# Gathering a key row and its adjacency column with one indirect DMA, in a graph-attention kernel

### What is the reference?

```python
N, D = 4096, 512            # all f32; adj is 0/1, row i has an edge to m with chance ~ (1+i)**-0.5 * (1+m)**-0.5
q = x @ Wq.T + bq
k = key @ Wk.T + bk
v = value @ Wv.T + bv
scores = einsum('nd,md->nm', q, k) / N ** 0.5
adj_scores = scores * adj
adj_scores = where(abs(adj_scores) < 1e-5, -1e9, adj_scores)
prob = softmax(adj_scores, axis=-1)
y = einsum('nm,md->nd', prob, v) @ Wm.T + bm
out = layernorm(x + y, axis=-1)
```

### Which lines change?

The host lays `adj_cols` and `key` out as one array `key_adj` of (N + 1) * T rows of KA = 640 floats: for every key and every tile the key's 512 floats and, behind them, that tile's 128 adjacency floats. One indirect DMA brings both into `key_adj_g`. The former key gather skipped unused slots by its bounds check; the joint gather reads a row of zeros for them, and the clearing of the key buffer by GpSimd goes. VD goes from 3 to 4. The buffers that the weights borrow move with the new layout.

```diff
+KA = D + P
-VD = 3
-AD = 6
+VD = 4
...
-        key_g = sb("key_g", [P, KD, CH, D])
-        adj_g = sb("adj_g", [P, AD, CH, P])
+        key_adj_g = sb("key_adj_g", [P, KD, CH, KA])
...
             def gather_keys(t):
                 b = t % KD
                 if t in START:
                     pool.wait_ge(index_ready, (START.index(t) + 1) * (2 * CH))
                 if t >= KD:
                     pool.wait_ge(keyT_adjT_ps, t - KD + 1)
                 for c in range(CH):
                     pool.indirect_dma_start(
-                        key_g[:, b, c, :], None, key,
-                        bass.IndirectOffsetOnAxis(index[:, t, c:c + 1], 0),
-                        bounds_check=N - 1, oob_is_err=False,
-                    ).then_inc(key_gathered[b], 16)
+                        key_adj_g[:, b, c, :], None, key_adj,
+                        bass.IndirectOffsetOnAxis(index[:, t, CH + c:CH + c + 1], 0),
+                    ).then_inc(key_adj_gathered[b], 16)
...
-            def gather_adj(t):
-                b = t % AD
-                if t >= AD:
-                    pool.wait_ge(keyT_adjT_ps, t - AD + 1)
-                for c in range(CH):
-                    pool.indirect_dma_start(
-                        adj_g[:, b, c, :], None, adj_cols,
-                        bass.IndirectOffsetOnAxis(index[:, t, CH + c:CH + c + 1], 0),
-                    ).then_inc(adj_gathered[b], 16)
...
-            nc.gpsimd.memset(key_flat, 0.0).then_inc(gather_zeroed, 1)
...
             def adj_transposes(t):
-                pe.wait_ge(adj_gathered[t % AD], (t // AD + 1) * (16 * CH))
...
                 for c in range(CH):
-                    mm = nc.tensor.transpose(bank[2][0:R, c * P:(c + 1) * P], adj_g[:, t % AD, c, 0:R], ident)
+                    mm = nc.tensor.transpose(bank[2][0:R, c * P:(c + 1) * P], key_adj_g[:, t % KD, c, D:D + R], ident)
...
-    adj_cols = np.zeros(((N + 1) * T, P), adj.dtype)
-    adj_cols[:N * T, :R] = adj_rows.transpose(2, 0, 1).reshape(N * T, R)
+    key_adj = np.zeros((N + 1, T, KA), adj.dtype)
+    key_adj[:N, :, :D] = key[:, None, :]
+    key_adj[:N, :, D:D + R] = adj_rows.transpose(2, 0, 1)
```

More of the change, by code:

```diff
@@ L69, with build @@
 S_REST = SLOTS - 1
-def build(nc, adj_tiles, adj_cols, key, valueT, x, xT, wq, wk, wv, wmT, bm, consts, table, out):
+def build(nc, adj_tiles, key_adj, valueT, x, xT, wq, wk, wv, wmT, bm, consts, table, out):
     with ExitStack() as ctx:
@@ L130, in build @@
         m_right = qT[:, 1, :, :]
-        key_g = sb("key_g", [P, KD, CH, D])
-        key_flat = key_g[:, :, :, :].rearrange("p b c d -> p (b c d)")
-        w_left, w_right = (key_flat[:, i * 2048:(i + 1) * 2048].rearrange("p (e d) -> p e d", e=DC) for i in range(2))
+        key_adj_g = sb("key_adj_g", [P, KD, CH, KA])
+        gathered_flat = key_adj_g[:, :, :, :].rearrange("p b c d -> p (b c d)")
+        w_left, w_right = (gathered_flat[:, i * 2048:(i + 1) * 2048].rearrange("p (e d) -> p e d", e=DC) for i in range(2))
+        w_sum, u_sum = (gathered_flat[:, 4096 + i * 512:4096 + (i + 1) * 512] for i in range(2))
         v_g = sb("v_g", [P, VD, CH, D])
-        adj_g = sb("adj_g", [P, AD, CH, P])
         keyT = sb("keyT", [P, DC, SLOTS])
@@ L145, in build @@
         beta_sum = score[:, :]
-        adj_flat = adj_g[:, :, :, :].rearrange("p b c k -> p (b c k)")
-        w_sum, u_sum = (adj_flat[:, i * 512:(i + 1) * 512] for i in range(2))
         x_buf = sb("x_buf", [P, XB, D])
@@ L186, in build @@
         x_in = [sem(f"x_in{i}") for i in range(XB)]
-        adj_gathered = [sem(f"adj_gathered{i}") for i in range(AD)]
-        key_gathered = [sem(f"key_gathered{i}") for i in range(KD)]
+        key_adj_gathered = [sem(f"key_adj_gathered{i}") for i in range(KD)]
         v_gathered = [sem(f"v_gathered{i}") for i in range(VD)]
@@ L268, in build @@
         g_copied = sem("g_copied")
-        g_adj_in = sem("g_adj_in")
         g_key_in = sem("g_key_in")
@@ L512, in _ @@
                 load_adj(t)
-            pool.wait_ge(gather_zeroed, 2)
             pool.wait_ge(index_ready, 2 * CH)
@@ L516, in _ @@
                 gather_keys(t - 16)
-                gather_adj(t - 16)
                 pool.wait_ge(v_ps, units)
@@ L521, in _ @@
                 gather_keys(t)
-                gather_adj(t)
             for i in range(3):
@@ L537, in _ @@
                     gather_keys(i + KD)
-                    gather_adj(i + KD)
             with overflow(pool) as n:
@@ L555, in _ @@
                                 pool.indirect_dma_start(
-                                    adj_g[:, 0, c, :], None, adj_cols,
+                                    key_adj_g[:, 0, c, :], None, key_adj,
                                     bass.IndirectOffsetOnAxis(index_now[:, CH + c:CH + c + 1], 0),
[L558 to L563, removed]
                                 ).then_inc(g_key_in, 16)
@@ L688, in keys @@
             def keys(t):
-                pe.wait_ge(key_gathered[t % KD], (t // KD + 1) * (16 * CH))
+                pe.wait_ge(key_adj_gathered[t % KD], (t // KD + 1) * (16 * CH))
                 if t >= 1:
@@ L693, in keys @@
                     for a in range(DC):
-                        nc.tensor.transpose(key_bank[c][:, a * P:(a + 1) * P], key_g[:, t % KD, c, a * P:(a + 1) * P],
-                                            ident)
+                        nc.tensor.transpose(key_bank[c][:, a * P:(a + 1) * P],
+                                            key_adj_g[:, t % KD, c, a * P:(a + 1) * P], ident)
             def adj_transposes(t):
-                pe.wait_ge(adj_gathered[t % AD], (t // AD + 1) * (16 * CH))
                 if t >= 1:
@@ L814, in _ @@
                                     mm = nc.tensor.transpose(key_bank[c][:, a * P:(a + 1) * P],
-                                                             key_g[:, 0, c, a * P:(a + 1) * P], ident)
+                                                             key_adj_g[:, 0, c, a * P:(a + 1) * P], ident)
                                 mm.then_inc(g_keyT_ps, 1)
-                            wait_apart(pe, g_adj_in, it * (16 * CH) + 16 * CH)
                             for c in range(CH):
-                                mm = nc.tensor.transpose(bank[2][0:R, c * P:(c + 1) * P], adj_g[:, 0, c, 0:R], ident)
+                                mm = nc.tensor.transpose(bank[2][0:R, c * P:(c + 1) * P], key_adj_g[:, 0, c, D:D + R], ident)
                             mm.then_inc(g_adjT_ps, 1)
@@ L1515, in layout @@
         "adj_tiles": np.ascontiguousarray(adj_rows.reshape(T, R, K4, P, NG).transpose(0, 3, 1, 2, 4)).reshape(T, P, -1),
-        "adj_cols": adj_cols,
-        "key": key,
+        "key_adj": key_adj.reshape((N + 1) * T, KA),
         "valueT": np.ascontiguousarray(value.reshape(NB, P, 4, DC, P).transpose(0, 4, 3, 2, 1)).reshape(NB, P, DC, 512),
```

### Where does the old version spend its time?

The page is one execution under the profiler, slowest core; times in us unless marked ns, Lnnn a source line. Parts: engine busy times, 40 slices in busy tenths (PEclk is TensorE's granted clock), DMA queues, the critical chain, the costliest instruction groups (busy, mean ns, idle before and its releaser), DMA issues.

```text
span 486.1 us, 5650 instructions
## 1 busy us (share of the span) xinstructions
PE 444.0 (91%) x1536; PEld 246.8 (51%) x1536; DVE 317.3 (65%) x923; ACT 191.2 (39%) x447; POOL 248.6 (51%) x251
## 2 busy tenths in 40 slices
PE   9999999999999889999889798998979899889982
PEld 5444444444444455666455465655645455555651
DVE  0258535993487067989997685976937675435684
ACT  1232413433341433434443353453444345335573
POOL 2110005007672166877777776766766666661410
PEclk9999999999999998999999899999989999998997
DMA  8999999999999999998999866999757566562553
GB/s 329 363 221 285 283 290 257 226 267 316 332 311 343 268 281 241 248 285 242 229 239 321 267 188 241 257 249 324 200 150 245 166 204 227 165 212 80 156 188 112
DMA packets 34693, 119.25 MB, mean 245 GB/s; under 512 B 6767, under 2 KB 7023, under 8 KB 32610
## 3 DMA queue, kind: packets, MB, share of 16 engines
q0 software_dynamic: 18480, 70.45, 57.6%
q1 hardware_dynamic: 12866, 28.51, 16.4%
q10 hardware_dynamic: 3312, 19.89, 10.3%
HBM read 139.78 MB, written 17.56 MB: 324 GB/s over the span
## 4 chain that ended last, share of the span: by engine, by line
PE 63%; DVE 14%; another core or an unknown queue 8%; ACT 8%; issue 6%; ACTq 0%; DVEq 0%
PE bank L584 23%; PE bank L594 15%; PE bank L713 8%; PE bank L737 5%; PE bank L635 3%; PE bank L647 3%; PE bank L694 3%; ACT keyT L922 2%; DVE stats L1296 2%; ACT y_buf L969 2%; ACT qT L906 2%; DVE big L1077 1%; PE bank L724 1%; DVE score L1261 1%
## 5 line engine op out<-in xcount | busy, mean ns | idle before, releaser
L594 PE MATMUL bank<-big,M 128*128 128x472 f32 (+1 forms) x288 | 125.0, 562 | 8.4 <-ACT qT L906 7.4
L584 PE MATMUL bank<-y_buf,big 128*128 128x512 f32 x256 | 111.6, 594 | 0.7 <-ACT y_buf L881 0.7
L481 POOL DMA_INDIRECT v_g<-table,index x70 | 73.6, 1052 | 70.2 <-PE bank L737 20.6
L470 POOL DMA_INDIRECT key_g<-key,index x70 | 75.8, 1082 | 21.4 <-issue 21.4
L713 PE MATMUL bank<-keyT,qT 128*118 128x256 f32 x280 | 70.8, 398 | 15.1 <-ACT keyT L922 8.5
L492 POOL DMA_INDIRECT adj_g<-adj_cols,index x70 | 71.3, 1018 | 21.3 <-issue 21.3
L594 PEld LDWEIGHTS bank<-big,M 128*128 128x128 f32 x288 | 52.9, 195 | 57.1 <-issue 43.2
L584 PEld LDWEIGHTS bank<-y_buf,big 128*128 128x128 f32 x256 | 48.1, 190 | 59.4 <-issue 57.9
L713 PEld LDWEIGHTS bank<-keyT,qT 128*118 128x118 f32 x280 | 51.5, 188 | 42.1 <-ACT keyT L922 16.9
L461 POOL DMA_DIRECT2D big<-adj_tiles x35 | 19.9, 571 | 103.2 <-PE bank L584 68.1
L1077 DVE TENSOR_TENSOR big<-big 128x1888 bf16<-128x1888 bf16 x35 | 39.8, 1138 | 42.0 <-DMA big<-adj_tiles 42.0
(11 more groups left out here) (124 smaller groups left out, 510.5 us busy)
## 6 DMA issues: line engine op xcount, KB each, us to landing
big<-adj_tiles POOLq DMA_DIRECT2D x35, 944.0 KB
x_buf<-x SPq DMA_DIRECT2D x35, 256.0 KB
out<-y_buf SPq DMA_DIRECT2D x34, 256.0 KB
big<-valueT ACTq DMA_DIRECT2D x8, 1024.0 KB
big<-xT SPq DMA_DIRECT2D x7, 944.0 KB
table<-qT ACTq DMA_DIRECT2D x5, 1024.0 KB
table<-y_buf ACTq DMA_DIRECT2D x3, 1024.0 KB
big<-xT ACTq DMA_DIRECT2D x2, 944.0 KB
```

The costliest lines, as they stand in the source:

```text
L470: pool.indirect_dma_start(key_g[:, b, c, :], None, key, bass.IndirectOffsetOnAxis(index[:, t, c:c + 1], 0), bounds_check=N - 1, oob_is_err ...
L481: pool.indirect_dma_start(v_g[:, b, c, :], None, table, bass.IndirectOffsetOnAxis(index[:, t, c:c + 1], 0), bounds_check=N - 1, oob_is_err ...
L584: mm = nc.tensor.matmul(bank[4 + t % 2][:, :], col_buf[nb % 2][:, d, k * P:(k + 1) * P], G[:, d, :], start=(d == 0), stop=(d == DC - 1))
L594: mm = nc.tensor.matmul(ps[:, 0:n], M[:, d, a * P:(a + 1) * P], xT_buf[nb % 2][:, d, 0:n], start=(d == 0), stop=(d == DC - 1))
```

### How fast was the old version?

| what | value |
|---|---|
| median of 3 runs | 457.7 us (457.26 to 459.94) |
| span of the profiled execution | 486.1 us |
| PE / PEld busy | 444.0 us (91%) / 246.8 us (51%) |
| DVE busy | 317.3 us (65%) |
| ACT busy | 191.2 us (39%) |
| POOL busy | 248.6 us (51%) |
| DMA packets, bytes | 34693, 119.25 MB |
| software DMA queue (q0) | 18480 packets, 70.45 MB, 57.6% of 16 engines |

### Faster or slower?

New time over old: 0.9965, so close to no change.

The kernel took 457.26 us, the median of 20 runs (456.69 to 458.38); the kernel before, 459.19 us in 20 runs of its own (457.26 to 461.86). The ratio is 0.9965, with a 95% interval of 0.9951 to 0.9979: 0.35% or 1.6 us faster (the two medians stand 1.9 us apart). Part of the difference is in the spread: 13 of the 20 runs of before took over 458.4 us, and none of the 20 after.

The account below looks back on a forecast made before the run. The prediction took TensorE to set the pace in the tile loop, VectorE close behind. From 457.7 us it took 1.7 us, a tenth of TensorE's 17.0 us idle time: 456.0 us, range 449 to 461.

Parts of the forecast that it names:

- TensorE paces the loop and GpSimd isn't on the path: Tile loop, 200 to 400 us: TensorE busy 45.0 to 46.9 of 50 us; almost none of the removed gathers on the path.
- the wait of 1.77 us: At a V' gather GpSimd waits 1.77 us for its buffer, so it isn't ahead of TensorE on the path.
- the fourth V' buffer buys slack where there is no wait: V' products on TensorE: only 0.5 us idle before them, none ending on a gather, so the buffer buys only slack.
- The size, 1.7 us forecast: Tile loop: a tenth of TensorE's 17.0 us idle from 200 to 400 us, 1.7 us, put on the change.
- The mechanism, DMA traffic eased so that loads land sooner: DMA engines, 0.85 to 0.92 busy: same bytes in fewer packets, so adjacency tiles and other loads land a little sooner.
- GpSimd free of its backlog in the stretch where VectorE is full: First window from 200 us, VectorE 46.3 and GpSimd 40.0 us busy: a possible indirect gain within the 1.7 us.
- The other side, 2,560-byte gathers out of a larger array landing late: Late gathers or held-up adjacency tiles cost 0.25 us in each of 35 tiles, 8.8 us: 466 us; slower by over 1% 0.11.

### Why was the prediction right, and where it wasn't?

The main cause of the measured 1.6 us is that two gathers fewer are issued in each tile, four in place of six. With the two gathers put back into the kernel after, and nothing else changed, it took 460.77 us and, on another chip, 460.40 us, 1.0034 and 1.0030 of the kernel before on the same chip; the kernel after is at 0.9965. On the chip of the 460.77 us the joint gather with three V' buffers took 456.73 us. The fourth V' buffer has no part in the gain: alone it gave 0.9991 (0.9958 to 1.0024), and the joint gather without it 0.9949. Whether it is the issue time on GpSimd or the 2,240 packets fewer that count, no run separates.

- **That TensorE paces the loop and GpSimd isn't on the path: right.** 81 us of GpSimd's busy time went (247.9 us in a second profile of the unchanged kernel, 166.9 after), and the time fell by 1.6. GpSimd only waits longer, 97.3 us instead of 8.3 us, for TensorE to free a V' buffer. The prediction called VectorE close behind TensorE from 200 to 250 us; by its own row VectorE was ahead there, 46.3 against 45.7 us busy. And the wait of 1.77 us in which it saw GpSimd held by a V' buffer ended on a release that the row calls "remote", which names no buffer.
- **That the fourth V' buffer buys slack where there is no wait: right**, as these two runs show.
- **The size, 1.7 us forecast against 1.6 measured: right in number, by luck.** It was a tenth of 17.0 us of TensorE idle time from 200 to 400 us, and the tenth had no row behind it. A second profile of the unchanged kernel has 4.2 us there, of which a tenth is 0.4. The 17.0 us belonged to one execution, whose span of 486.1 us stood 28 us above the timed runs; that gap was in plain sight and should have barred its waits from any sum.
- **The mechanism, DMA traffic eased so that loads land sooner: not borne out, and this is the step that failed.** The prediction had the same bytes come in fewer packets; the packets fell by 2,241, but the bytes rose from 119.25 to 121.58 MB. In two profiles without the stray waits the adjacency tiles for VectorE land in 13.1 us before and 13.2 after, the x tiles in 4.7 and 5.6 us. The DMA engines' share in the four windows from 200 to 400 us is 0.92, 0.90, 0.91, 0.76 before and 0.98, 0.87, 0.90, 0.71 after. Loading the tiles of x earlier, into more buffers than the five that the kernels have, gave the kernel before nothing (458.11 us with six x buffers, 0.9992), nor did it help with the gathers put back (461.03 us with seven against 460.40 us with five on one chip). But the kernel after took 459.59 us with seven x buffers, 1.0005 of before on that chip, so seven may cost something by themselves, and late x tiles aren't ruled out.
- **"GpSimd free of its backlog in the stretch where VectorE is full": the half that the traces bear out in part.** Two traces, six gathers a tile and four, differ in three of 34 tile intervals, by 0.67 us in sum. The largest, 0.41 us, is where GpSimd's issuing overlaps VectorE's softmax steps before the probabilities' transposes: 0.60 us for one of them with six gathers, 0.35 us with four, and TensorE waits 0.37 us longer for it. In another, 0.14 us, the same step takes 0.50 against 0.32 us. So some 0.7 of the 1.6 us may be VectorE slowed while GpSimd issues. That is read from two traces, whose spans differ by 1.9 us, 1.0 us of it from before the first gather was issued. It is not isolated by a run: the kernel with the gathers put back moves more bytes as well.
- **The other side, 2,560-byte gathers out of a larger array landing late: didn't come.** The key transposes' idle time is 0.7 us before and after.

What stays open is the rest, about 1 us, which is in the spread: 13 of 20 runs of before above 458.4 us and none of 20 after. TensorE's clock doesn't account for it. Among executions on one chip with a mean granted clock of 0.995 or more, the ten of the kernel before have a median of 458.2 us and the seven with the joint gather and three V' buffers one of 456.4 us. The profiles show several losses that come and go: an x tile late by 1.5 to 3.5 us in three profiles with six gathers and five x buffers; TensorE's clock granted at 0.74 to 0.81 from 185 to 190 us in five of the eleven profiles, one of them of the kernel after, and at 0.66 from 170 to 175 us in a sixth; and a start of the tile loop between 166.3 and 168.4 us, with both numbers of gathers. Which of these six gathers make more frequent, no run here says. Nor is the gain shown on every chip: on one of the three chips the only kernel with four gathers was the one with seven x buffers, and it was no faster than before.

### What carries over to other kernels?

Compare a profile's span with the timed runs before reading its waits: 28 us of difference meant that the waits weren't the kernel's, and a second profile cost less than any theory built on the first. Merging gathers saves issue time gather by gather, since one of 640 floats cost GpSimd no more than one of 512 (1037 against 1082 ns), but a kernel that another engine paces gets little of it back, here 1.6 us for 81. A route that is seen in a few traces, such as the late x tile, has to be taken away on the same chip as its reference before it is believed, and the remedy has to be tried alone as well: the kernel after took 459.59 us with seven x buffers where 457.3 were expected.

### What did the runs show of the hardware?

A VectorE tensor_scalar over 118x256 floats, 294 ns in the median, took up to 548 ns with six gathers a tile, and at most 295 ns with four. One over 118x254 floats, 322 ns in the median, took up to 600 ns with six and up to 472 ns with four. TensorE's granted clock fell in some executions from 185 to 190 us, after it had waited 2.2 to 2.3 us for VectorE: 0.76 in the profile after, 0.79 with the fourth V' buffer alone, 0.81 with the gathers put back, and 1.00 in the second profile of before, which had the same wait. Windows of the profile after:

```profile
180.00:185.00 5.00, 2.76 (x10) 1.51 (x8) 4.12 (x13) 1.33 (x5) 3.43 (x4) 0.90 1.09 353
185.00:190.00 5.00, 4.91 (x19) 3.00 (x19) 4.38 (x11) 1.54 (x4) 0.00 (x0) 0.76 1.03 275
```

and of the joint gather with three V' buffers:

```profile
180.00:185.00 5.00, 2.21 (x9) 1.37 (x8) 4.12 (x13) 1.29 (x4) 3.23 (x4) 1.00 1.09 293
185.00:190.00 5.00, 4.93 (x21) 3.00 (x22) 4.54 (x11) 2.41 (x5) 0.00 (x0) 1.00 1.01 275
```

With the drop the third tile interval is 10.52 us, without it 9.47 us: 1.05 us for one drop, between two traces whose other intervals agree to within 0.03 us. The mean clock is between the two levels of 1.2 and 2.4 GHz, so part of the stretch ran at the lower.
